# Attention sums moved ahead of weighted values, one batch's projection moved between the other's groups, expert weighing and loads re-ordered, x added on VectorE

## The chip, the cores and the metric

One Trainium2 chip, eight cores, each working alone on two of the sixteen batches with no exchange between them. The metric is the device time of the slowest core, in microseconds (us). The engines are named as in the profile: PE (TensorE), DVE (VectorE), ACT (ScalarE), POOL (GpSimd), SP (the queue that issues nearly all transfers).

## What is computed

For a batch of 128 tokens of width 128, with a context of 77 keys: a layer norm, gated cross-attention with 16 heads of 8, added to x; then a layer norm and a gated mixture of 8 experts (the best 2 weigh in, all are computed), added again.

```python
x = x + tanh(g_xattn) * attn(layernorm(x), ctx)      # rmsnorm on q and k, softmax, @ Wproj
n = layernorm(x)
probs = softmax(n @ Wg + bg)                          # top 2 of 8, renormalised -> combine
for e in range(8):
    h = silu(n @ W1[e] + b1[e]) * (n @ W3[e] + b3[e])
    out = out + combine[..., e:e+1] * (h @ W2[e] + b2[e])
x = x + tanh(g_ffn) * out
```

## The kernel before

The order of every engine's work is written out by hand; engines wait for each other by counting semaphores only. Each core has two batches (b = 0, 1).

**Attention.** Scores are laid out as keys x (heads, tokens) in four groups r of four heads. ACT turns each group of scores into exponentials (`prob`, L364). TensorE then makes, for each batch and group, two blocks of four small products: `weighted(b, r)` (values times probabilities, L772) and `summed(b, r)` (the sums of the probabilities, L779). When a batch has all four sums, DVE takes the reciprocal (L542) and multiplies (L545, `divide`). `attended(b)` (L791) projects the result onto a bank that `centered(b)` (L785, L786) has begun, ACT squares and sums it (L382), POOL takes the power -0.5 (L294), DVE scales (L555, `normed`), `turn_x2` (L795) turns it, and DVE copies it out (L559): this is the normed input of the experts. The projection not centred, with x added to it, also starts the accumulator `acc_ps` of the output: L845 adds x by a product with the identity, L849 the projection. Where a batch's line isn't ready, filler matmuls (`warm`, L714) run.

**Experts.** Work goes in 16 pairs t of hidden blocks, two pairs to an expert e. `up_gate(t)` makes two products of the input into banks (an up half and a gate half), ACT applies silu to the up half (L411), DVE multiplies with the gate half (L638, `hidden`). From expert 1 on, each fp32 product is split in three: weights and inputs in a high and a low part (L702 to L704). The weights' high parts are made by ACT (L326) and the low ones by POOL (L268, `split_lo`); the hidden values' high part by ACT (L422, `high`), the low part by POOL (L307) or DVE (L648, `low`). `down(t)` projects back; TensorE issues `up_gate(t + 3)` ahead of `down(t)`. The first pair of expert e from e = 2 on waits until expert e-2 has been read from its bank (`y_read`), which is done by `weigh(e)` on DVE (L671): times the combine weights, broadcast over all partitions; `add(e)` (L680) then adds it to `acc_ps`. `ADDED` names the pairs t behind whose `hidden(t)` DVE weighs experts 0 to 5.

**The combine weights' way.** DVE routes in eleven small steps; TensorE turns the weights (L935) behind `up_gate(4)`; ACT copies them out behind the third silu and a cast (L437), its fourth silu stands behind that; SP sends them to memory (L249) and loads them back broadcast, expert by expert (L254).

**SP's queue.** The inputs, then 24 loads of 256 KB of expert weights in the order of `LOADS`, each issued when the one three ahead of it has landed; only then the combine weights' way, and the output.

Of the kernel before, what the change touches and what calls it, by code (L numbers as in the profile page):

```python
# [8 lines left out]
NB = BATCHES // CORES  # L9
P = 128  # L10
# [7 lines left out]
EXPERTS = 8  # L18
# [42 lines left out]
WARM = dict(x2=2)  # L61
# [5 lines left out]
LOADS = [(1, 0), (1, 1), (0, 0), (0, 1), (0, 2), (1, 2)] + [(e, k) for e in range(2, EXPERTS) for k in range(NCH)]  # L67
AHEAD = 3
ADDED = (6, 7, 9, 11, 13, 15)
# [16 lines left out]
def build(nc, in_a, in_b, in_g, in_w, c_rows, out):  # L86
# [3 lines left out]
    with ExitStack() as stack:  # L90
# [3 lines left out]
        def sem(name):  # L94
            return stack.enter_context(nc.semaphore(name))
# [60 lines left out]
        den_ps = [bank[1][:, P:2 * P], bank[5][:, 0:P]]  # L156
# [49 lines left out]
        rows_out = sem("rows_out")  # L206
# [28 lines left out]
        @block.sync  # L235
        def _(sp):
            sp.dma_start(a_sb[:, 0:XT_AT], in_a[:, 0:XT_AT]).then_inc(a_in, 16)  # L237
            sp.dma_start(a_sb[:, XT_AT:A_W], in_a[:, XT_AT:A_W]).then_inc(xT_in, 16)  # L238
            sp.dma_start(b_sb[:, :], in_b[:, 0:WP_AT]).then_inc(b_in, 16)  # L239
            for i in range(BLK):  # L240
                sp.dma_start(wp_sb[rows(i), :], in_b[:, WP_AT:B_W].rearrange("(r i d) c -> i r d c", r=ROWG, i=BLK)[i]  # L241
                             ).then_inc(wp_in, 16)
            for n, (e, k) in enumerate(LOADS):
                if n >= AHEAD:
                    ahead_e, ahead_k = LOADS[n - AHEAD]
                    sp.wait_ge(w_in[ahead_e][ahead_k], 16)
                sp.dma_start(w_raw[:, e, piece(k)], in_w[e, :, piece(k)]).then_inc(w_in[e][k], 16)  # L247
            sp.wait_ge(cT_done, 1)
            sp.dma_start(c_rows, cT[:, :]).then_inc(rows_out, 16)  # L249
            sp.wait_ge(rows_out, 16)  # L250
            for e in range(EXPERTS):
                if e >= 2:
                    sp.wait_ge(c_in[e - 2], 16)
                sp.dma_start(cbc[:, e, :], c_rows[e:e + 1, :].to_broadcast([P, T])).then_inc(c_in[e], 16)  # L254
            sp.wait_ge(out_ready, NB)
            sp.dma_start(out, acc[:, :]).then_inc(out_done, 16)
            sp.wait_ge(out_done, 16)

        @block.gpsimd
        def _(pool):  # L260
# [34 lines left out]
            for k in range(2):  # L295
                split_lo(2, k)
# [143 lines left out]
        def _(dve):  # L440
# [96 lines left out]

            def divide(b):
                dve.wait_ge(den_full, b + 1)
                if b == 0:  # L540
                    dve.wait_ge(o_full, 1)
                ve.reciprocal(rden[:, b, :], den_ps[b]).then_inc(rden_done, 1)  # L542
                dve.wait_ge(rden_done, b + 1)
                dve.wait_ge(o_full, b + 1)
                ve.tensor_tensor(oT[:, b, :], o_ps[b], rden[:, b, :], ALU.mult).then_inc(oT_done, 1)  # L545
# [4 lines left out]
            divide(0)  # L550
            divide(1)

# [12 lines left out]

            normed(0)
            x2_copy(0)
# [106 lines left out]
            def add(e):  # L674
                dve.wait_ge(y_read, e + 1)
                if e == 0:
                    dve.wait_ge(base_full, 1)
                else:
                    dve.wait_ge(acc_done, e)
                ve.tensor_tensor(acc_ps if e < EXPERTS - 2 else acc[:, :], acc_ps, yt[:, e % 2, :],  # L680
                                 ALU.add).then_inc(acc_done, 1)

            router_steps(FIRST_STEPS)
            for t in range(PAIRS):
                if t == PAIRS - 1:
                    low(t - 1)
                hidden(t)
                if on_vector(t - 1) and t < PAIRS - 1:
                    low(t - 1)
                if t in ADDED:  # L690
                    weigh(ADDED.index(t))
                    add(ADDED.index(t))

# [5 lines left out]
        def _(pe):  # L699
# [8 lines left out]

            SPARE = bank[0]

            def warm(n, into):

                for _ in range(n):
                    nc.tensor.matmul(into[:, 0:2 * P], filler[:, 0:P], filler[:, 0:2 * P], start=True, stop=True)  # L714
# [62 lines left out]
            def summed(b, r):  # L777
                for i in range(BLK):
                    ins = mm(den_ps[b][rows(i), :], ones[:, rows(r)], probs[:, b, r, cols(i)],  # L779
                             start=(r == 0 and b == 1), stop=(r == ROWG - 1), skip_group_check=True)  # L780
                if r == ROWG - 1:
                    ins.then_inc(den_full, 1)
# [5 lines left out]
            def attended(b):  # L788
                pe.wait_ge(oT_done, b + 1)
                pe.wait_ge(wpc_done, 1)  # L790
                mm(c_ps[b], oT[:, b, :], wpc[:, :], start=False, skip_group_check=True).then_inc(c_full, 1)  # L791

# [33 lines left out]
            summed(0, 0)  # L826
# [5 lines left out]
            less_max(1, range(ROWG))  # L832
            for r in range(1, ROWG):
                pe.wait_ge(probs_done, r + 1)
                weighted(0, r)
                summed(0, r)
            for r in range(ROWG):
                pe.wait_ge(probs_done, nth(1, r) + 1)
                if r == ROWG - 1:
                    centered(0)  # L840
                summed(1, r)
                weighted(1, r)
            attended(0)
            centered(1)
            mm(acc_ps, ident, xT, stop=False, skip_group_check=True)  # L845
            attended(1)
            pe.wait_ge(wpg_done, 1)
            for b in range(NB):
                mm(acc_ps[:, cols(b)], wpg[:, :], oT[:, b, :], start=False, stop=False, skip_group_check=True)  # L849
            turn_x2(0)  # L850
            warm(WARM["x2"], SPARE)

# [22 lines left out]

            def up_gate(t):
# [10 lines left out]
                for m, (dst, full) in enumerate(((up[t], up_full), (gate[t], gate_full))):  # L887
                    if m == 0 and t > 2:
                        pe.wait_ge(silu_done, 2 * before(t) + 2)
                    elif m == 1 and on_vector(t - 3):  # L890
                        pe.wait_ge(low_done, (t - 3 - EP) // 2 + 1)
                    elif m == 1 and t > 2:
                        pe.wait_ge(h_done, 2 * (t - 3) + 2)
                    for k in range(2):
                        c = m * FF + (2 * (t % EP) + k) * P
                        ins = three(dst[:, k * T:(k + 1) * T], w_hi[:, slot(e), c:c + P], w_lo[:, slot(e), c:c + P],
                                    x2h[:, :], x2l[:, :])
                    ins.then_inc(full, 1)
# [29 lines left out]
            for t in range(PAIRS):  # L928
                if t + LAG < PAIRS:
                    up_gate(t + LAG)  # L930
                if t == 1:
                    pe.wait_ge(route_step, ROUTED)
                    pe.wait_ge(silu_done, 6)
                    for b in range(NB):
                        ins = nc.tensor.transpose(cT_ps[:, cols(b)], cw[:, b, :], ident)  # L935
                    ins.then_inc(cT_full, 1)
# [68 lines left out]
```

## Time and profile before

| | us |
|---|---|
| median of 3 runs (70.63 to 70.75) | 70.63 |
| the profiled execution's own time | 70.7 |
| its span on the slowest core (cores 68.0 to 69.1) | 69.1 |
| PE busy in the span | 60.7 |
| ACT / DVE / POOL busy | 45.1 / 43.0 / 39.0 |

The span goes from a core's first to its last instruction; the profiled time has 1.6 us around it. The profile's page is of core 7, the slowest. In the timeline each row is an instruction or a run of like ones with its start and its length; the end of a matmul is modelled, and matmuls overlap: a stream's pace is the distance of the starts. Behind it in brackets stands how long the engine stood idle and what ended that. A run of matmuls of fp32 has two records for each.

### The profile page before, as it was taken

The page shows a single profiled execution, that of the slowest core. Times are in us where ns is not written, and L with a number is a line of the kernel's source. Part 1 is how long each engine was busy: PE and PEld are TensorE (multiplying, and loading weights), DVE is VectorE, ACT ScalarE, POOL GpSimd, SP SyncE. Part 2 cuts the span into 40 slices and gives each one's busy share as a digit, 9 for nine tenths or more (in the row PEclk, how much of TensorE's full clock was granted, in tenths as well). Part 3 has the DMA queues.
Part 4 walks back from the last instruction along what each step waited for, and adds up shares of the span by engine and source line. Part 5 has one row for each costly group of instructions (what it writes and reads, how often), then busy time and mean ns, then how long its engine had stood idle before and what let it go on. Part 6 is the DMA issues. An engine that isn't in the chain of part 4 may idle for free.

```text
span 69.1 us, 1986 instructions; the slowest of 8 cores (68.0 to 69.1 us)
## 1 busy us (share of the span) xinstructions
PE 60.7 (88%) x551; PEld 51.9 (75%) x551; DVE 43.0 (62%) x132; ACT 45.1 (65%) x107; POOL 39.0 (56%) x45
## 2 busy tenths in 40 slices
PE   0799997999999889999997999399999999998910
PEld 0679943246697678999986889299999999997800
DVE  2923697872534642778925767487677786789650
ACT  1648849864590576599959999919888777572000
POOL 4900064700590359967944999999989794700000
PEclk9999999999999999999999999999999999999999
DMA  0763844877878885689971602251415000000002
GB/s 0 173 121 64 284 151 146 235 200 202 204 180 197 237 199 134 159 211 266 158 286 63 160 5 87 69 112 53 142 39 125 5 0 0 0 0 9 0 0 76
DMA packets 5499, 8.21 MB, mean 119 GB/s; under 512 B 744, under 2 KB 2288, under 8 KB 5488
## 3 DMA queue, kind: packets, MB, share of 16 engines
q1 hardware_dynamic: 5344, 8.07, 44.0%
q8 instruction: 5, 0.08, 0.6%
q14 instruction: 6, 0.05, 0.2%
q10 hardware_dynamic: 144, 0.00, 0.1%
HBM read 7.93 MB, written 0.14 MB: 117 GB/s over the span
## 4 chain that ended last, share of the span: by engine, by line
DMA 53%; PE 29%; SPq 8%; DVE 3%; issue 3%; DVEq 0%
DMA w_raw<-in_w 45%; PE bank L702 10%; PE bank L704 9%; PE bank L703 9%; DMA wide<-c_rows 5%; SPq L241 4%; DMA c_rows<-cT 4%; SPq L247 2%; PE bank L707 1%; DVE early L671 1%; DVE wide L638 1%; SPq L239 1%; DVE early L663 1%; SPq L238 1%; SPq L237 1%
## 5 line engine op out<-in xcount | busy, mean ns | idle before, releaser
L268 POOL TENSOR_TENSOR w_lo<-w_raw,w_hi 128x512 fp32r<-128x512 f32 (+1 forms) x21 | 26.0, 1266 | 6.2 <-DVE w_hi L549 4.4
L702 PE MATMUL bank<-x2h,w_hi 128*128 128x256 f32 x56 | 16.1, 288 | 0.5 <-ACT wide L411 0.5
L411 ACT ACTIVATE wide<-bank,b_sb 128x256 f32<-128x256 f32 x32 | 13.4, 471 | 4.7 <-PE bank L704 4.5
L703 PE MATMUL bank<-x2h,w_lo 128*128 128x256 f32 x56 | 15.6, 279 | 0.0
L704 PE MATMUL bank<-x2l,w_hi 128*128 128x256 f32 x56 | 15.6, 279 | 0.0
L702 PEld LDWEIGHTS bank<-x2h,w_hi 128*128 128x128 f32 x56 | 10.6, 188 | 1.2 <-issue 1.2
L326 ACT CAST w_hi<-w_raw 128x512 fp32r<-128x512 f32 (+1 forms) x19 | 11.4, 612 | 0.0
L703 PEld LDWEIGHTS bank<-x2h,w_lo 128*128 128x128 f32 x56 | 10.5, 188 | 0.0
L704 PEld LDWEIGHTS bank<-x2l,w_hi 128*128 128x128 f32 x56 | 10.5, 188 | 0.0
L307 POOL TENSOR_TENSOR hl<-wide,hh 128x512 fp32r<-128x512 f32 (+1 forms) x7 | 7.9, 1141 | 3.8 <-ACT hh L422 3.8
L638 DVE SCALAR_TENSOR_TENSOR wide<-bank,b_sb,wide 128x256 f32<-128x256 f32 x18 | 7.9, 479 | 3.1 <-ACT wide L411 1.8
L702 PE MATMUL bank<-hh,w_hi 128*128 128x256 f32 x26 | 7.6, 292 | 1.4 <-DVE early L671 1.4
L638 DVE SCALAR_TENSOR_TENSOR bank<-bank,b_sb,wide 128x256 f32<-128x256 f32 x14 | 6.2, 487 | 4.1 <-PE bank L704 2.3
L704 PE MATMUL bank<-hl,w_hi 128*128 128x256 f32 x26 | 7.4, 284 | 0.0
L703 PE MATMUL bank<-hh,w_lo 128*128 128x256 f32 x26 | 7.3, 282 | 0.0
L707 PE MATMUL bank<-filler 128*128 128x256 f32 (+1 forms) x12 | 5.2, 589 | 2.2 <-DVE bias_k L458 2.2
L702 PEld LDWEIGHTS bank<-hh,w_hi 128*128 128x128 f32 x26 | 4.9, 190 | 1.9 <-issue 1.8
L364 ACT ACTIVATE wide<-bank 77x512 f32<-77x512 f32 x8 | 4.3, 591 | 2.4 <-PE bank L707 2.4
L707 PEld LDWEIGHTS bank<-filler 128*128 128x128 f32 x12 | 2.9, 259 | 3.5 <-issue 3.1
L648 DVE TENSOR_TENSOR hl<-bank,hh 128x512 fp32r<-128x512 f32 x7 | 4.8, 685 | 0.3 <-ACT hh L422 0.3
L704 PEld LDWEIGHTS bank<-hl,w_hi 128*128 128x128 f32 x26 | 4.9, 189 | 0.0
L703 PEld LDWEIGHTS bank<-hh,w_lo 128*128 128x128 f32 x26 | 4.9, 188 | 0.0
(147 smaller groups left out, 110.2 us busy)
## 6 DMA issues: line engine op xcount, KB each, us to landing
w_raw<-in_w SPq DMA_DIRECT2D x24, 256.0 KB, 3.9
wide<-c_rows SPq DMA_DIRECT2D x8, 128.0 KB, 3.1
a_sb<-in_a SPq DMA_DIRECT2D x1, 270.0 KB, 3.0
a_sb<-in_a SPq DMA_DIRECT2D x1, 128.0 KB, 3.0
out_T<-early SPq DMA_DIRECT2D x1, 128.0 KB, 1.7
b_sb<-in_b SPq DMA_DIRECT2D x1, 116.0 KB, 4.5
wp_sb<-in_b SPq DMA_DIRECT2D x4, 16.0 KB
gates<-in_g ACTq DMA_DIRECT2D x1, 1.0 KB, 3.2
```

The costliest lines, as they stand in the source:

```text
L241: sp.dma_start(wp_sb[rows(i), :], in_b[:, WP_AT:B_W].rearrange("(r i d) c -> i r d c", r=ROWG, i=BLK)[i]).then_inc(wp_in, 16)
L268: nc.gpsimd.tensor_tensor(w_lo[:, slot(e), s], w_raw[:, e, s], w_hi[:, slot(e), s].bitcast(f32), ALU.subtract).then_inc(lo_done[e], 1)
L307: nc.gpsimd.tensor_tensor(hl[:, t % HB, s], hf[:, t % FFB, s], hh[:, t % HB, s].bitcast(f32), ALU.subtract).then_inc(hl_done, units)
L326: nc.scalar.copy(w_hi[:, slot(e), s], w_raw[:, e, s]).then_inc(hi_done[e], 1)
L364: nc.scalar.activation(probs[:, b, r, :], score[b][r][0:KEYS, :], ACT.Exp).then_inc(probs_done, 1)
L411: nc.scalar.activation(hf[:, t % FFB, k * T:(k + 1) * T], up[t][:, k * T:(k + 1) * T], ACT.Silu, bias=b1[:, 2 * t + k:2 * t + k + 1]).then ...
L638: ve.scalar_tensor_tensor(out=gate[t][:, s] if on_vector(t) else hf[:, t % FFB, s], in0=gate[t][:, s], scalar=b3[:, 2 * t + k:2 * t + k + ...
L648: ve.tensor_tensor(hl[:, t % HB, :], gate[t][:, :], hh[:, t % HB, :].bitcast(f32), ALU.subtract).then_inc(low_done, 1)
L702: nc.tensor.matmul(dst, a_hi, b_hi, start=start, stop=False)
L703: nc.tensor.matmul(dst, a_lo, b_hi, start=False, stop=False)
L704: return nc.tensor.matmul(dst, a_hi, b_lo, start=False, stop=stop)
L707: return nc.tensor.matmul(dst, a, b, start=start, stop=stop, **more)
```

## The change

TensorE: all four sums of batch 0 come ahead of its weighted values of groups 1 to 3; batch 1's sums of groups 2 and 3 come ahead of its weighted values of groups 1 to 3; batch 0's centering and projection stand between batch 1's second and third sums, its part of the accumulator and its turn ahead of batch 1's projection. The product with the identity and the two fillers are taken out. The combine weights are turned between the up half and the gate half of pair 4. Batch 0's sums go to another bank.

DVE: reciprocal and product of a batch are two steps, with batch 0's norm scaling ahead of batch 1's product; x is added to the accumulator by a DVE addition behind pair 5; expert 5 is weighed behind pair 14 in place of 15, now ahead of the low part of pair 14.

POOL: a low part of expert 2's weights stands behind each of the two powers, where both stood behind the second.

SP: the three loads of expert 7 are issued behind the broadcasts of experts 1, 2 and 3, out of the list of loads.

```diff
-WARM = dict(x2=2)
-LOADS = [(1, 0), (1, 1), (0, 0), (0, 1), (0, 2), (1, 2)] + [(e, k) for e in range(2, EXPERTS) for k in range(NCH)]
+LOADS = [(1, 0), (1, 1), (0, 0), (0, 1), (0, 2), (1, 2)] + [(e, k) for e in range(2, EXPERTS - 1) for k in range(NCH)]
 AHEAD = 3
-ADDED = (6, 7, 9, 11, 13, 15)
+LAST_LOADS = (1, 2, 3)
+ADDED = (6, 7, 9, 11, 13, 14)
...
-        den_ps = [bank[1][:, P:2 * P], bank[5][:, 0:P]]
+        den_ps = [bank[0][:, P:2 * P], bank[5][:, 0:P]]
...
                 sp.dma_start(cbc[:, e, :], c_rows[e:e + 1, :].to_broadcast([P, T])).then_inc(c_in[e], 16)
+                if e in LAST_LOADS:
+                    load(EXPERTS - 1, LAST_LOADS.index(e))
...
             for b in range(NB):
                 pool.wait_ge(csum_done, b + 1)
                 nc.gpsimd.tensor_tensor(rx[:, b:b + 1], csum[:, b:b + 1], neg_half[:, :], ALU.pow).then_inc(rx_done, 1)
-            for k in range(2):
-                split_lo(2, k)
+                split_lo(2, b)
...
+            def invert(b):
+                dve.wait_ge(den_full, b + 1)
+                ve.reciprocal(rden[:, b, :], den_ps[b]).then_inc(rden_done, 1)
+
             def divide(b):
-                dve.wait_ge(den_full, b + 1)
-                if b == 0:
-                    dve.wait_ge(o_full, 1)
-                ve.reciprocal(rden[:, b, :], den_ps[b]).then_inc(rden_done, 1)
                 dve.wait_ge(rden_done, b + 1)
                 dve.wait_ge(o_full, b + 1)
                 ve.tensor_tensor(oT[:, b, :], o_ps[b], rden[:, b, :], ALU.mult).then_inc(oT_done, 1)
...
-            divide(0)
-            divide(1)
...
+            invert(0)
+            divide(0)
+            invert(1)
             normed(0)
+            divide(1)
             x2_copy(0)
             normed(1)
             x2_copy(1)
...
                 if e == 0:
-                    dve.wait_ge(base_full, 1)
+                    dve.wait_ge(x_added, 1)
...
+            def add_x():
+                dve.wait_ge(base_full, 1)
+                ve.tensor_tensor(acc_ps, acc_ps, xT, ALU.add).then_inc(x_added, 1)
...
+                if t == ADDED[0] - 1:
+                    add_x()
                 if t in ADDED:
...
+            def moved(b):
+                mm(acc_ps[:, cols(b)], wpg[:, :], oT[:, b, :], start=(b == 0), stop=False, skip_group_check=True)
...
             pe.wait_ge(probs_done, 1)
             weighted(0, 0)
-            summed(0, 0)
...
             less_max(1, range(ROWG))
+            for r in range(ROWG):
+                pe.wait_ge(probs_done, r + 1)
+                summed(0, r)
             for r in range(1, ROWG):
-                pe.wait_ge(probs_done, r + 1)
                 weighted(0, r)
-                summed(0, r)
-            for r in range(ROWG):
-                pe.wait_ge(probs_done, nth(1, r) + 1)
-                if r == ROWG - 1:
-                    centered(0)
-                summed(1, r)
+            pe.wait_ge(probs_done, nth(1, 0) + 1)
+            summed(1, 0)
+            weighted(1, 0)
+            pe.wait_ge(probs_done, nth(1, 1) + 1)
+            summed(1, 1)
+            centered(0)
+            attended(0)
+            pe.wait_ge(probs_done, nth(1, 2) + 1)
+            summed(1, 2)
+            pe.wait_ge(probs_done, nth(1, 3) + 1)
+            summed(1, 3)
+            for r in range(1, ROWG):
                 weighted(1, r)
-            attended(0)
             centered(1)
-            mm(acc_ps, ident, xT, stop=False, skip_group_check=True)
+            pe.wait_ge(wpg_done, 1)
+            moved(0)
+            turn_x2(0)
             attended(1)
-            pe.wait_ge(wpg_done, 1)
-            for b in range(NB):
-                mm(acc_ps[:, cols(b)], wpg[:, :], oT[:, b, :], start=False, stop=False, skip_group_check=True)
-            turn_x2(0)
-            warm(WARM["x2"], SPARE)
+            moved(1)
...
+            def turn_weights():
+                pe.wait_ge(route_step, ROUTED)
+                pe.wait_ge(silu_done, 6)
+                for b in range(NB):
+                    ins = nc.tensor.transpose(cT_ps[:, cols(b)], cw[:, b, :], ident)
+                ins.then_inc(cT_full, 1)
...
                 for m, (dst, full) in enumerate(((up[t], up_full), (gate[t], gate_full))):
+                    if m == 1 and t == EP + 2:
+                        turn_weights()
...
-                if t == 1:
-                    pe.wait_ge(route_step, ROUTED)
-                    pe.wait_ge(silu_done, 6)
-                    for b in range(NB):
-                        ins = nc.tensor.transpose(cT_ps[:, cols(b)], cw[:, b, :], ident)
-                    ins.then_inc(cT_full, 1)
```

## Rows read from the trace of the kernel before

**Rows 1.** Cores' view: span and mean granted TensorE clock.

```profile
core 0: 69.0 us, clock 1.000
...
core 7: 69.1 us, clock 1.000
```

**Rows 2.** Timeline, core 7: start, us, engine, line, operation xcount [idle before <-releaser].

```profile
20.16 0.96 DVE L542 RECIPROCAL rden<-bank 128x128 f32<-128x128 f32 x1 [1.88 <-PE bank L707]
...
37.89 0.41 SPq L249 DMA_DIRECT2D c_rows<-cT  x1
...
44.20 0.42 DVE L671 TENSOR_TENSOR early<-bank,wide 128x256 f32<-128x256 f32 x1 [0.78 <-DMA wide<-c_rows]
...
44.87 0.36 PE L702 MATMUL bank<-hh,w_hi 128*128 128x256 f32 x1 [1.04 <-DVE early L671]
```

**Rows 3.** Timeline, core 0, the attention stage's second half.

```profile
19.20 0.43 PE L707 MATMUL bank<-wide,va 77*32 77x128 f32 x8
...
20.92 0.96 DVE L542 RECIPROCAL rden<-bank 128x128 f32<-128x128 f32 x1 [1.88 <-PE bank L707]
...
21.62 0.40 PE L707 MATMUL bank<-wide,va 77*32 77x128 f32 x8
...
21.96 0.49 PE L707 MATMUL bank<-center,a_sb 128*128 128x128 f32 x2
...
22.49 0.43 PE L707 MATMUL bank<-wide,ones 77*32 77x128 f32 x8
...
23.06 0.96 DVE L542 RECIPROCAL rden<-bank 128x128 f32<-128x128 f32 x1 [0.71 <-PE bank L707]
...
23.07 0.49 PE L707 MATMUL bank<-wpc,oT 128*128 128x128 f32 x2
...
23.39 0.39 PE L707 MATMUL bank<-center,a_sb 128*128 128x128 f32 x2
...
24.19 0.29 DVE L545 TENSOR_TENSOR oT<-bank,rden 128x128 f32<-128x128 f32 x1 [0.17 <-DVE rden L542]
...
24.73 0.46 PE L707 MATMUL bank<-wpc,oT 128*128 128x128 f32 x2 [0.29 <-DVE oT L545]
...
24.83 0.35 DVE L555 TENSOR_SCALAR xn<-bank,rx 128x128 f32<-128x128 f32 x1 [0.35 <-POOL rx L294]
```

**Rows 4.** Timeline, core 0, around expert 2's first down-projection.

```profile
43.18 1.31 POOL L307 TENSOR_TENSOR hl<-wide,hh 128x512 fp32r<-128x512 f32 x1
...
44.09 0.41 DVE L671 TENSOR_TENSOR early<-bank,wide 128x256 f32<-128x256 f32 x1
...
44.76 0.35 PE L702 MATMUL bank<-hh,w_hi 128*128 128x256 f32 x1 [0.17 <-issue]
```

**Rows 5.** Chain of waits, core 7: start us, us, what.

```profile
45.23 0.12 PE bank L703
```

**Rows 6.** Timeline, core 0, the turn of the combine weights.

```profile
34.27 0.87 ACT L411 ACTIVATE wide<-bank,b_sb 128x256 f32<-128x256 f32 x2
...
36.04 0.38 PE L935 MATMUL bank<-ident_sb,cw 128*8 128x128 f32 x2
...
36.51 0.36 ACT L437 COPY cT<-bank 8x256 f32<-8x256 f32 x1 [0.86 <-PE bank L935]
...
37.74 0.36 PE L702 MATMUL bank<-x2h,w_hi 128*128 128x256 f32 x1 [0.46 <-ACT wide L411]
```

**Rows 7.** Timeline, core 0, the last pairs.

```profile
60.93 0.68 DVE L648 TENSOR_TENSOR hl<-bank,hh 128x512 fp32r<-128x512 f32 x1
...
63.26 0.41 DVE L671 TENSOR_TENSOR early<-bank,wide 128x256 f32<-128x256 f32 x1
...
63.85 0.43 DVE L680 TENSOR_TENSOR bank<-bank,early 128x256 f32<-128x256 f32 x1 [0.17 <-DVE early L671]
...
63.93 0.36 PE L702 MATMUL bank<-hh,w_hi 128*128 128x256 f32 x1 [0.38 <-DVE early L671]
```

**Rows 8.** The page's part 2: granted TensorE clock in 40 slices, in tenths.

```profile
PEclk9999999999999999999999999999999999999999
```

More of the change, by code:

```diff
@@ L205, in build @@
         y_read, acc_done, out_ready = (sem(n) for n in ("y_read", "acc_done", "out_ready"))
-        rows_out = sem("rows_out")
+        rows_out, x_added = sem("rows_out"), sem("x_added")
         c_in = [sem(f"c_in{e}") for e in range(EXPERTS)]
@@ L242, in _, with load @@
                              ).then_inc(wp_in, 16)
+            def load(e, k):
+                sp.dma_start(w_raw[:, e, piece(k)], in_w[e, :, piece(k)]).then_inc(w_in[e][k], 16)
             for n, (e, k) in enumerate(LOADS):
@@ L246, in _ @@
                     sp.wait_ge(w_in[ahead_e][ahead_k], 16)
-                sp.dma_start(w_raw[:, e, piece(k)], in_w[e, :, piece(k)]).then_inc(w_in[e][k], 16)
+                load(e, k)
             sp.wait_ge(cT_done, 1)
@@ L707, in mm @@
                 return nc.tensor.matmul(dst, a, b, start=start, stop=stop, **more)
[L709 to L714, printed above, removed]
             def hold(widths, into):
@@ L779, in summed @@
                     ins = mm(den_ps[b][rows(i), :], ones[:, rows(r)], probs[:, b, r, cols(i)],
-                             start=(r == 0 and b == 1), stop=(r == ROWG - 1), skip_group_check=True)
+                             start=(r == 0), stop=(r == ROWG - 1), skip_group_check=True)
                 if r == ROWG - 1:
```

## The prediction

> **What bounds the kernel now.** I read the cores first. The profiled execution's slowest core is core 7 with 69.1 us, but core 0 stands at 69.0 [rows 1], and the two are slow for different reasons. Core 7 has its first reciprocal of the attention stage at 20.16 us [rows 2], core 0 at 20.92 [rows 3]: core 0 is 0.76 us behind by then. Later core 7 loses a stretch that core 0 doesn't. Its third expert's down-projection stands 1.04 us for the vector engine, and the vector engine had stood 0.78 us for the broadcast of the combine weights [rows 2]; on core 0 the same matmul has 0.17 us of idle time [rows 4]. 1.04 - 0.17 = 0.87, less 0.76 is 0.1: just the difference of the two spans. So a wait that only core 7 has is worth at most 0.1 us to the time, and the sum must be made on core 0.
>
> Then the chain of waits, only to see what it is made of: from 45 us on it is expert matmuls at 0.12 us each, one behind another (over a hundred such rows) [rows 5]. TensorE is the bound wherever it isn't made to wait, so what counts is each gap in it, in order of time. On core 0 behind the attention stage there are three: before the up half of pair 5 at 37.74, 0.46 us, for ScalarE [rows 6]; before the first down-projection of expert 2 at 44.76 [rows 4]; and near the end before the down-projection at 63.93, 0.38 us, for VectorE's weighing of expert 5 [rows 7]. In the attention stage what ends last is batch 1's line: sums, reciprocal, product, projection, norm, turn; all the dense expert work stands behind its turn.
>
> **Part 1: the turn of the combine weights, inside the fourth up/gate.** Before, the transposes start at 36.04, the copy of them on ScalarE waits 0.86 us for them and starts at 36.51, the fourth pair's activation follows it, and the matmul at 37.74 waits for that [rows 6]. Moved ahead of the gate half they pass 6 matmuls of 0.12 us [rows 5], 0.71 us. The transposes need the third activation, which ends at 34.27 + 0.87 = 35.14 [rows 6]; TensorE would reach them at 36.04 - 0.71 = 35.33, so they are hardly held. ScalarE's copy, its activation, and TensorE's matmul move by about 0.68. I take 0.65; the bounds are 0.46 (the idle time alone [rows 6]) and 0.71.
>
> **Part 2: the down-projection at 44.76.** It is held by two things that end together: POOL's low part ends at 43.18 + 1.31 = 44.49, the weighing at 44.09 + 0.41 = 44.50 [rows 4]. Both hang from ScalarE's activations, through an unbroken run of work, so both move with part 1 by 0.68, TensorE by 0.65. The gap stays but for some 0.04. The addition of x now sits on VectorE between pairs 5 and 6, where it waited for ScalarE; it is an addition of 128x256 in a bank such as takes 0.43 [rows 7]. If that cover were gone it would hold the weighing, and TensorE, by up to 0.43. Bounds for this part: -0.3 (the gap is cut where POOL and VectorE run ahead) to +0.43.
>
> **Part 3: the loads of expert 7 behind the broadcasts.** On core 7 the combine weights leave for memory at 37.89 [rows 2]; on core 0 the copy ends at 36.51 + 0.36 = 36.87 [rows 6], 36.11 in core 7's time. So SP held them 1.78 us, with weight loads ahead of them in its queue. Three loads fewer stand there now. Core 7's wait of 0.87 should go, but by the cores' comparison this is worth 0.1 us only, already in the choice of core 0. What is queued behind: each moved load is issued at once behind a broadcast, the next broadcast waits for one two before it, and expert 7's casts are the last on ScalarE's list. I put it at nothing on core 0; bounds 0 to +0.87 if the broadcasts come late there.
>
> **Part 4: the weighing of expert 5 one pair earlier.** Before: the low part of pair 13 starts at 60.93 (0.68), the weighing at 63.26 (0.41), its addition at 63.85 (0.43, 0.17 behind the weighing), TensorE at 63.93, which is 0.26 behind the weighing's end of 63.67 [rows 7]. Now the weighing follows pair 13's low part: starts near 61.54 (these start some 0.08 ahead of the recorded end of their forerunner), ends 61.95; addition 62.12 to 62.55; low part of pair 14, same 0.68, 62.47 to 63.15. The last low part is now what TensorE waits for, and 63.15 + 0.26 = 63.41. Gain 63.93 - 63.41 = 0.52. Bounds: 0.38 (the idle time) and 0.67 (no wait at all, TensorE following its last matmul).
>
> **Part 5: the attention stage.** A block (four small products) takes (21.62 - 19.20)/11 = 0.22 [rows 3]. From 19.20 before: six blocks, six more, the centering of batch 0 at 21.96, then batch 1's last sums at 22.49; its reciprocal starts 0.57 later at 23.06, its product at 24.19, TensorE takes it at 24.73 [rows 3]. Now, from the same 19.20: four sums (one of them, batch 0's first, used to sit in an earlier hole and costs its 0.22 here) end at 20.08, so batch 0's reciprocal begins at 19.86 + 0.57 = 20.43 + 0.05 for the switch of operands, 20.48, against 20.92; product 21.61 to 21.90. Six blocks follow to 21.40, the centering (0.53 [rows 3]) to 21.93 or, with the 0.12 it had of waiting, 22.05. Batch 0's projection, now ahead of batch 1's last two sums, waits for 21.90 + 0.25 = 22.15 and takes 0.32 (23.07 to 23.39 [rows 3]): 22.47. Two sums: the last starts at 22.71, against 22.49. One block fewer and one projection more come to +0.10, the wait for the product +0.12. Batch 1's reciprocal: 23.28 to 24.24. Now batch 0's norm scaling (0.35) stands on VectorE ahead of batch 1's product; its factor is there (before, 24.83 - 23.07 = 1.76 behind the projection [rows 3], now 23.91), so it runs 24.16 to 24.51, half of it in the hole of 0.17 that the product had, and the product starts at 24.43 instead of 24.19. +0.24, and batch 1's projection and turn with it. POOL's split (some 1.3, a part of expert 2's weights) now stands between the two powers: from 23.9 to 25.2, and the second power is asked for some 1.2 behind batch 1's projection, near 26: not held, with under 1 us of cover, beyond which the line would wait for all that is over. The turn and first work of batch 0 come about 0.7 earlier, but batch 1's turn is the last in, so TensorE merely idles longer before it, over 1 us. The matmul that added x and the two fillers are gone, but they lay where TensorE waited anyway: nothing. I take +0.24; bounds -0.1 (one block fewer, projection hidden) and +0.5 (every new wait breaking the loading ahead, some 0.12 each).
>
> **Sum on core 0:** 0.65 + 0.04 + 0.52 - 0.24 = 0.97; 69.0 - 0.97 = 68.03. The other cores have the same steps from earlier fronts, so core 0 stays the slowest. What lies around the span was 70.7 - 69.1 = 1.6: 69.6; the median of the runs is 0.07 below the profiled one, hence 69.55.
>
> **The rivals.**
> (a) The attention stage pays instead of costing: batch 1's line comes up to 0.3 earlier than I have it (the projection hides beside the small blocks and the norm scaling slips behind the product). 69.0 to 69.3. For it: all these prices are of blocks that overlap; against: VectorE's order is fixed by the code.
> (b) An expert wait is only replaced: x's addition, the broadcasts, or a held transpose cost 0.3 to 0.8 of the gain: 69.8 to 70.4. For it: POOL is without a break around 44 us. Against: the runs of work start 0.68 earlier.
> (c) The slower side: TensorE's clock. The change takes two filler matmuls away and opens an idle stretch of over 1 us before batch 1's turn. If the clock fell there from 2.4 to 1.2 GHz, every expert matmul of 0.12 [rows 5] would take 0.24; a dozen of them, one pair, costs 1.4 us and eats the gain of 1.1, so this decides from about ten matmuls on; at some seventeen it gives 71.5. Against it: the granted clock is 9 (90% or more) in all forty slices, through the opening waits and through core 7's gap of 1.04 [rows 2, 8].
> The Trainium skill, "TensorE: Matmul & The Clock Gate", Part 1, has the throttled clock as the default, with activity releasing it and idleness bringing it back; that speaks against taking fillers out, and by it the time would be (c)'s. The trace shows no fall at a gap as long.
> (d) The change does nothing that counts: part 1's gap reopens at the next wait and the tail's moves to the last projection. 70.6.
>
> **How the numbers follow.** Forecast (69.3 to 69.8) 0.62; (a) 0.14; (b) 0.13; (d) 0.04; (c) 0.07. The 80% range takes the forecast, all of (a) and half of (b): 69.0 to 70.15. About 0.2% (0.14 us) is what a measurement can tell from no change. Faster: 0.62 + 0.14 + 0.13 = 0.89; same: 0.04; slower: 0.07.
>
> **What would show it.** Right: the wait for ScalarE near 37 gone on all cores; at 44 still a gap of some 0.2 on the cores, and core 7's long one gone; the last gap cut from 0.38 to about nothing; batch 1's turn about 0.24 later, though batch 0's is earlier. Wrong: batch 1's turn earlier or over 0.5 later; a granted clock below 9 behind it; a broadcast as the releaser of a weighing; a front so unlike the one before, on the slowest core, that the sum starts from another place.

## The result, and the profile after

| | before | after |
|---|---|---|
| median, us | 70.69 (4 runs, 70.63 to 70.81) | 71.4 (4 runs, 71.2 to 71.62) |
| profiled execution: time, slowest span | 70.7, 69.1 | 71.2, 69.4 |
| the rest around that span | 1.6 | 1.8 |

The ratio is 1.0089 with a 95% interval of 1.006 to 1.0117: 0.9% slower, where 69.55 us and faster was forecast. Ratios leave out runs over 1.5% above their kernel's fastest and runs in which one die is slower at a lower clock. The cores' view of after, which answers to [rows 1]:

```profile
core 0: 69.4 us, clock 0.970
...
core 5: 68.3 us, clock 1.000
```

Seven cores end at 68.3 or earlier, core 0 at 69.4, and core 0 alone has a low mean clock. The page of after, core 0, shows where, in the line that was all nines before [rows 8]:

```profile
PEclk9999999999559999999999999999999999999997
```

Two slices, 17.4 to 20.8 us, are at half speed. The windows of core 0 of after (stretch; busy us of PE, PEld, DVE, ACT, POOL with their instructions; then granted clock, DMA share, GB/s) and its timeline there, with VectorE's copy of batch 1's turned maxima and batch 1's turn:

```profile
17.00:17.50 0.50, 0.39 (x9) 0.21 (x5) 0.05 (x1) 0.42 (x1) 0.00 (x0) 0.95 0.74 107
17.50:18.00 0.50, 0.50 (x4) 0.28 (x8) 0.39 (x2) 0.50 (x2) 0.00 (x0) 0.50 0.70 238
18.00:19.00 1.00, 1.00 (x12) 0.27 (x4) 0.57 (x2) 0.16 (x1) 0.62 (x1) 0.50 0.61 129
...
20.00:21.00 1.00, 1.00 (x24) 0.93 (x25) 0.00 (x0) 1.00 (x3) 0.92 (x1) 0.57 0.85 258
21.00:22.00 1.00, 1.00 (x46) 1.00 (x42) 0.45 (x1) 1.00 (x3) 0.00 (x0) 1.00 0.75 203
```

```profile
16.67 0.43 PE L718 MATMUL bank<-wide,va 77*32 77x128 f32 x8
17.20 0.30 PE L835 MATMUL bank<-ident_sb,m_t 128*128 128x128 f32 x1
17.43 2.00 PE L718 MATMUL bank<-q_blk,kn 32*77 32x512 f32 x8
17.61 0.29 DVE L540 CAST mS<-bank 128x128 fp32r<-128x128 f32 x1 [0.55 <-PE bank L835]
18.43 1.50 PE L718 MATMUL bank<-mS,pick 32*77 32x128 f32 x16
19.86 1.54 PE L718 MATMUL bank<-wide,ones 77*32 77x128 f32 x32
...
28.30 0.30 PE L802 MATMUL bank<-ident_sb,xn 128*128 128x128 f32 x1 [1.09 <-DVE xn L556]
```

The same stretch of before, core 0, in the timeline (here too the copy of the maxima, batch 1's turn at 26.95, and then the issue of the output):

```profile
17.07 0.43 PE L707 MATMUL bank<-wide,va 77*32 77x128 f32 x8
17.31 0.40 PE L707 MATMUL bank<-wide,ones 77*32 77x128 f32 x8
17.64 0.33 PE L829 MATMUL bank<-ident_sb,m_t 128*128 128x128 f32 x1
17.90 1.10 PE L707 MATMUL bank<-q_blk,kn 32*77 32x512 f32 x8
...
18.08 0.29 DVE L536 CAST mS<-bank 128x128 fp32r<-128x128 f32 x1 [0.62 <-PE bank L829]
...
26.95 0.30 PE L795 MATMUL bank<-ident_sb,xn 128*128 128x128 f32 x1
...
66.98 0.34 SPq L256 DMA_DIRECT2D out_T<-early  x1
```

Before, TensorE had batch 0's first sums between its first weighted values and the turn of batch 1's maxima. The change moved that block behind the turn, and a hole is left: busy 0.39 of the 0.5 us to 17.50. On core 0 the clock fell there from 2.4 to 1.2 GHz until about 20.9: the score matmuls take 2.00 us instead of 1.10, and batch 1's turn comes 10.69 us behind the copy of the maxima, where the other seven cores have 9.08 or 9.09. A fall costs its core 1.60 us.

Which core falls changes: in the four runs of after 6 of 32 core runs fell, at least one in each, to spans of 69.4 to 69.8; no other core was above 68.5.

A core that doesn't fall shows the rest. Core 5 of after copies the maxima at 18.08 like core 0 of before, so the two can be laid side by side. It has the same hole, and its clock held:

```profile
17.50:18.00 0.50, 0.39 (x9) 0.24 (x9) 0.03 (x1) 0.45 (x1) 0.00 (x0) 1.00 1.01 221
```

Its timeline, to be held against [rows 3] (attention), [rows 6] (36.03), [rows 4] (44.27) and [rows 7] (from 60.45):

```profile
18.08 0.29 DVE L540 CAST mS<-bank 128x128 fp32r<-128x128 f32 x1 [0.55 <-PE bank L835]
...
20.41 0.96 DVE L544 RECIPROCAL rden<-bank 128x128 f32<-128x128 f32 x1 [1.38 <-PE bank L718]
...
22.09 0.46 PE L718 MATMUL bank<-wpc,oT 128*128 128x128 f32 x2
...
23.26 0.96 DVE L544 RECIPROCAL rden<-bank 128x128 f32<-128x128 f32 x1 [1.43 <-PE bank L718]
...
24.14 0.25 DVE L556 TENSOR_SCALAR xn<-bank,rx 128x128 f32<-128x128 f32 x1
24.39 0.29 DVE L549 TENSOR_TENSOR oT<-bank,rden 128x128 f32<-128x128 f32 x1
...
27.16 0.30 PE L802 MATMUL bank<-ident_sb,xn 128*128 128x128 f32 x1 [1.09 <-DVE xn L556]
...
36.03 0.36 ACT L441 COPY cT<-bank 8x256 f32<-8x256 f32 x1 [0.18 <-PE bank L891]
...
44.27 0.35 PE L713 MATMUL bank<-hh,w_hi 128*128 128x256 f32 x1 [0.17 <-issue]
...
60.45 0.68 DVE L653 TENSOR_TENSOR hl<-bank,hh 128x512 fp32r<-128x512 f32 x1
61.04 0.42 DVE L676 TENSOR_TENSOR early<-bank,wide 128x256 f32<-128x256 f32 x1
...
65.87 0.34 SPq L261 DMA_DIRECT2D out_T<-early  x1
```

The attention stage loses 0.21 (turn at 27.16 for 26.95), the experts gain 1.32 (65.87 - 27.16 = 38.71 for 40.03); the waits near 37 and near 63 are gone. The output leaves 1.11 earlier, yet the span is only 69.0 - 68.3 = 0.7 shorter: behind the issue of the output lie 68.3 - 65.87 = 2.43 for 2.02. The transfers of that stretch, 66 to 70 us in 40 slices, core 5 of after:

```profile
DMA  0000001699620000000000000002000000000000
...
q14 instruction: 1, 0.01, 0.7%
```

and core 0 of before:

```profile
DMA  0000000000000000004998200000000000000000
...
q1 hardware_dynamic: 144, 0.13, 9.4%
```

After, one transfer on an instruction queue stands alone near 68.7, behind the output; before has none there. It comes 0.4 us behind the span's end of 68.3, on the other cores 0.3 to 0.7 behind theirs, so nothing in the span waited for it. Over all cores the stretch from the issue of the output to the end of the span is 1.98 to 2.27 before and 2.43 to 2.64 after.

### The profile page after: what moved, and what is told of

Read it like the earlier page. It is cut to its first block, busy times and chain, and to the rows that moved or that the text cites. A ratio compares the mean times of both kernels' runs of the same rounds, so it can differ in the third digit from the quotient of the medians.

```text
span 69.4 us, 1977 instructions; the slowest of 8 cores (67.5 to 69.4 us)
## 1 busy us (share of the span) xinstructions
PE 61.8 (89%) x547; PEld 52.8 (76%) x547; DVE 43.1 (62%) x133; ACT 45.1 (65%) x107; POOL 38.9 (56%) x45
## 4 chain that ended last, share of the span: by engine, by line
PE 88%; issue 3%; DVE 3%; POOL 1%; ACT 0%; DVEq 0%; ACTq 0%; POOLq 0%
PE bank L718 43%; PE bank L713 15%; PE bank L715 14%; PE bank L714 14%; POOL rx L299 1%; PE bank L756 1%; PE bank L802 1%; DVE filler L457 1%; DVE early L668 1%; DVE xn L556 1%; PE bank L835 0%; ACT csq L386 0%; DVE early L663 0%; PE bank L891 0%; DVE eps_w L459 0%
```

## The experiments

Three marks are nearly the same on all cores of a kernel, so I read each kernel by them: A, from the copy of batch 1's maxima to batch 1's turn (before 8.87, after 9.09); B, from that turn to the issue of the output (40.03, 38.7); C, from there to the end of the span. To them comes D, time less slowest span. A "fall" is a core with a mean clock under 0.985. Some cores leave the marks without a fall: A is up to 0.8 longer on single cores (9.65 on core 4 of e12, 9.87 on core 0 of e2, both with a stall of TensorE in batch 1's sums for which the profile shows no cause), and B is up to 0.9 longer on cores where a broadcast comes late.

**Is the moved block the cause, and does work in the hole hold the clock?** e1 fills the hole with one fp32 filler, e2 moves only that block in the kernel before, e3 puts the removed fillers back at their old place instead (rival (c)'s place).

```diff
 # e1: after, and           # e5: one 128x256 filler in place of hold(...)
             weighted(0, 0)
+            pe.wait_ge(max_done[1], 1)
+            hold((P,), bank[5])
             pe.wait_ge(probs_done, 2)
 # e2: before, and
             weighted(0, 0)
-            summed(0, 0)
...
             less_max(1, range(ROWG))
+            summed(0, 0)
 # e3: after, and, before batch 1's turn
             moved(1)
+            for _ in range(2):
+                nc.tensor.matmul(bank[0][:, 0:2 * P], filler[:, 0:P], filler[:, 0:2 * P], start=True, stop=True)
```

> The changed kernel with one filler product (fp32, 128x128, two records, some 0.22 us, into a bank that is written anew behind it) put where batch 0's first sums used to stand, ahead of the turn of batch 1's maxima. Theory H: the clock of one or more cores falls at 17.5 us in the changed kernel because TensorE does less there since the sums left; the filler brings the work back. Then no core shows a clock of 0.97, the slowest span is some 68.3 to 68.6 and the time 69.7 to 70.0, ratio to before 0.987 to 0.99. Theory F (the fillers taken out ahead of batch 1's turn are the cause): the falls stay, 71.2 to 71.6. Theory S (chance, a state of the chip): falls on some core in about as many runs as in the changed kernel.

e1: 70.37 us (12 runs, 70.08 to 70.54), ratio 0.9947 (0.9917 to 0.9977). No fall in 96 core runs. My range (69.7 to 70.0) was missed by 0.4: D stayed at 1.84, and the filler holds the turn back by 0.12 (VectorE waits 0.67 us for it, not 0.55).

> The kernel before with one edit: batch 0's first sums leave the hole ahead of the turn of batch 1's maxima and stand behind batch 1's scores. Theory H: one or more cores fall to 0.64 of the clock or so for some 3.4 us from 17.5 on, cost about 1.6 on that core; and 0.22 for the block that is on the path now; slowest span 70.3 to 70.9, time 72.0 to 72.6, ratio 1.02 to 1.027. Theories F and S: no falls beyond those of before; 0.22 slower, 70.9.

e2: 71.94 (4 runs, 71.03 to 72.09), ratio 1.0109 (1.0003 to 1.0215). Three of four runs have a fall, 4 of 32 cores. The time is just below my 72.0 to 72.6 and the ratio well below my 1.02 to 1.027. In the trace A is 9.09 on five cores that don't fall (9.33 and 9.87 on two more) and 10.70 where it falls: the moved block alone brings both the 0.22 and the falls. Core 6 of e2, windows:

```profile
17.00:17.50 0.50, 0.39 (x9) 0.14 (x1) 0.18 (x1) 0.29 (x1) 0.00 (x0) 1.00 0.65 164
17.50:18.00 0.50, 0.50 (x5) 0.23 (x8) 0.27 (x2) 0.50 (x2) 0.00 (x0) 0.78 0.83 303
18.00:19.00 1.00, 1.00 (x12) 0.28 (x4) 0.69 (x3) 0.28 (x1) 0.50 (x1) 0.50 0.68 121
```

> The changed kernel with the two filler products (128x256) back ahead of batch 1's turn. Theory H: nothing changes, a core at 0.97 in every run, 71.2 to 71.6, ratio 1.007 to 1.012. Theory F: the falls are gone, 69.7 to 70.0.

e3: 71.59 (71.54 to 71.66), a fall in all four runs, 6 of 32 cores, in the kept trace at 17.5 to 21 as in after. The fillers taken out are not the cause.

**How small may the guard be?** e5 has a single 128x256 filler in the hole.

> The changed kernel with one short filler product (fp32r, 128x256, one record, 0.12 us) where the first one had the fp32 filler of two records. Theory H (the clock falls for want of TensorE's work ahead of the turn of batch 1's maxima): half the work back, so fewer falls than the changed kernel's 4 runs in 4, if any, and batch 1's maxima turned up to 0.1 earlier than with the long filler: 70.1 to 70.4 in runs without a fall. If the falls had gone with the first filler by chance, they are back here in about every run, 71.2 to 71.6.

e5: 70.23 (69.99 to 70.51), ratio 0.992 (0.9875 to 0.9965), no fall in 32. Timeline, core 0:

```profile
17.01 0.42 PE L718 MATMUL bank<-wide,va 77*32 77x128 f32 x8
17.36 0.39 PE L834 MATMUL bank<-filler 128*128 128x256 f32 x1
17.59 0.27 PE L837 MATMUL bank<-ident_sb,m_t 128*128 128x128 f32 x1
```

**The experts' part without the attention order** (e4), with the same filler in the hole behind the first sums (e6), and the tail's edit alone (e12).

```diff
 # e4: before, and
-ADDED = (6, 7, 9, 11, 13, 15)
+ADDED = (6, 7, 9, 11, 13, 14)
 # ... and the loads of expert 7 and turn_weights() as in the change
 # e6: e4, and
             summed(0, 0)
+            pe.wait_ge(max_done[1], 1)
+            warm(1, bank[5])
 # e12: before with the ADDED line alone
```

> The kernel before with only the edits behind the attention stage: combine weights turned inside pair 4, expert 5 weighed behind pair 14, expert 7's loads behind the broadcasts. x is still added by the product with the identity. All theories: no falls. The sum for these edits was 1.21 on a core without the long wait; the changed kernel's trace has 1.34 (from batch 1's turn to the issue of the output 38.69 against 40.03). So 69.3 to 69.5, ratio 0.981 to 0.983. If the clock falls here too, theory H is wrong.

e4: 70.09 (69.6 to 71.01), ratio 0.9884 (0.981 to 0.9958), above my 69.3 to 69.5. B is 38.69 in the old attention order too. One core of 32 fell (71.01), though the sums are in their old place. I had written that a fall here would refute the theory, and in its strict form it does: core 7 fell with TensorE busy all through the half microsecond ahead.

```profile
17.00:17.50 0.50, 0.50 (x17) 0.28 (x9) 0.15 (x1) 0.32 (x1) 0.00 (x0) 1.00 1.02 217
17.50:18.00 0.50, 0.50 (x5) 0.29 (x8) 0.23 (x2) 0.50 (x2) 0.00 (x0) 0.72 0.58 184
```

The hole is not the only way to a fall; it makes one more likely.

> The kernel before with the edits behind the attention stage, and one short filler behind batch 0's first sums, which stay where they were. Theory H: no core at 0.97 (without the filler it was one core run in 32, and five in 136 with the kernel before), batch 1's turn 8.87 to 9.0 behind the copy of its maxima, 38.7 from there to the issue of the output; 69.4 to 69.8, ratio 0.982 to 0.987. Theory S (chance alone): a fall in about one run in four.

e6: 70.03 (6 runs, 69.83 to 70.09), ratio 0.9885 (0.9851 to 0.9919), no fall in 48, A 8.87, B 38.7. Above my range (69.4 to 69.8) again; C, not looked at then, is 2.5.

> The kernel before with one edit, expert 5 weighed behind pair 14 in place of 15. The prediction had 0.52 for it. From batch 1's turn to the issue of the output 40.03 in the kernel before on a core without the long wait, so 39.51 here; the rest of the 1.33 that all expert edits gave, 0.8, is then the turn of the weights and what follows it.

e12: B 39.42, 0.1 below my 39.51, so the earlier weighing gives 0.61 of the 1.34. The other 0.73 is by subtraction the turn of the weights with the moved loads; e18 below says that it is the turn. C is 2.0. (One run.)

**Another attention order.** e7 keeps batch 0's first sums in the hole and puts batch 1's sums ahead of its weighted values; e8 and e11 add fillers.

```diff
 # e7: after, with
+            summed(0, 0)                    # ahead of the turn of the maxima
...
+            for r in range(ROWG - 1):
+                summed(1, r)
+            weighted(1, 0)
+            weighted(1, 1)
+            summed(1, 3)
+            weighted(1, 2)
+            weighted(1, 3)
+            centered(0)
+            attended(0)
 # VectorE: both products ahead of normed(0); POOL: both powers ahead of the splits
 # e8: e7, and hold((P,), bank[5]) in the first hole
 # e11: e7 without its added semaphore, one 128x256 filler in the first hole, 4 ahead of and 3 behind turn_x2(0)
```

> All of the change but its attention order: batch 0's first sums stay in the hole, batch 1's four sums all come ahead of its last weighted values and of batch 0's projection, VectorE does both batches' products before any norm scaling, POOL does both powers before splits. Worked out from the changed kernel's and the one before's rows: batch 1's last sums 0.8 earlier, its reciprocal then bound by batch 0's product, its turn 8.1 behind the copy of its maxima in place of 9.09 (changed) and 8.87 (before). Time 68.8 to 69.2 in runs without a fall, ratio 0.973 to 0.979; falls in about a quarter of the runs as in the kernel before, then 70.4. If what holds batch 1's turn is not its sums, 8.8 to 9.1 and 69.4 to 69.7.

e7: 71.13 (69.71 to 71.24); A 8.48 and B 38.97, a line 1.45 shorter than before, and yet three of four runs have a fall, 5 of 32 cores. The one run without (69.71) misses my 68.8 to 69.2 as well: A was to be 8.1, and falls were to come in a quarter of the runs. The fall now lies later. Core 3, timeline and windows:

```profile
23.73 0.39 PE L721 MATMUL bank<-oT,wpg 128*128 128x128 f32 x2
24.71 0.30 PE L805 MATMUL bank<-ident_sb,xn 128*128 128x128 f32 x1 [0.59 <-DVE xn L559]
25.55 0.68 PE L721 MATMUL bank<-x,w_raw 128*128 128x128 f32 x4 [0.54 <-DVE x L563]
```

```profile
26.00:27.00 1.00, 1.00 (x12) 0.93 (x10) 0.29 (x1) 0.48 (x2) 1.00 (x2) 1.00 0.66 207
27.00:28.00 1.00, 1.00 (x7) 0.96 (x6) 0.43 (x3) 0.65 (x2) 0.72 (x2) 0.62 0.68 131
28.00:29.00 1.00, 1.00 (x6) 1.00 (x6) 0.83 (x5) 0.79 (x2) 1.00 (x1) 0.50 0.92 287
```

> The same with the long filler (fp32, 128x128, two records) behind batch 0's first sums. Theory H: no falls at all, at the price of some 0.1 to 0.2 for the turn of the maxima coming later: 69.0 to 69.4 in every run, ratio 0.975 to 0.981.

e8: 71.58 (70.22 to 71.7), falls in six of seven runs, 10 of 56 cores, in the kept trace near 27. I had expected none: a guard in the first hole does nothing for the second.

> Batch 1's sums first as in the seventh and eighth runs, where the fall had moved to 27 us behind a second hole ahead of batch 0's turn: now four short fillers ahead of that turn, three behind it, one short filler behind batch 0's first sums, and no extra semaphore. Theory H (a fall follows a hole in TensorE's work, wherever it lies): no falls in 40 or more core runs, batch 1's turn 8.5 behind the copy of its maxima, slowest span 67.8 to 68.3, and with 1.6 outside 69.4 to 69.8. If falls go on at 27, the fillers don't count as work or the cause there is another: 71.0 to 71.4.

e11: 70.69 (12 runs, 69.92 to 75.78), ratio 0.9953 (0.9902 to 1.0005), above my 69.4 to 69.8, A 8.49, B 38.95, D 1.89 to 1.98. Fillers at the second hole hold the clock there: e7 and e8 have 15 falls in 88 core runs, e11 one in 96, and that one is of another size (mean clock 0.926, span 73.8). The interval includes 1, so e11 isn't shown to be faster than before.

**Where do the 0.2 us of D come from?** D is 1.49 to 1.67 in every kernel but those that have x added on VectorE, where it is 1.75 to 1.99. From e13 to e17 each kernel was run once (e14 twice). e9 drops the new semaphore from e5, e10 adds an unused one to e6; e13 is e6 with x added on VectorE in place of the product; e14 is e5 with the product back; e15 is e6 with POOL's order of the change; e16 is e6 without product and without addition (the output lacks x); e17 is e6 with both (x is in it twice).

```diff
 # e13, e17: e6, and                      # e13, e16: e6, and
+    if t == ADDED[0] - 1:
+        add_x()
-            mm(acc_ps, ident, xT, stop=False, skip_group_check=True)   # e13, e16; back in e14
```

> The changed kernel with the short filler as in the fifth run, and the semaphore that the change adds (x_added) taken out: the addition of x counts up base_full to 2 in its place. Every kernel built on the changed one has had 1.80 to 1.93 us between its slowest span and its time, every one built on the kernel before 1.55 to 1.62. Theory Q: what lies outside the span grows with the extra semaphore (27 declaring lines aside, it is the only thing set up that is new). Then 1.6 here, and the time 70.0 instead of 70.23. Rival: the 0.22 come from how the first or last instructions stand; then 1.84 stays and 70.2.

> The sixth run's kernel (expert edits on the kernel before, short filler) with one semaphore allocated that nothing uses. Theory Q: time less slowest span goes from 1.61 to about 1.83 if allocating is what counts, and the time from 70.03 to 70.25; if it stays at 1.61 an unused one is free, and only the ninth run can tell of a used one.

e9 keeps D at 1.80 to 1.90, e10 has 1.57 to 1.62 (70.16 us; 69.97 to 70.38): it isn't the semaphore. The 11 runs of e9 have a median of 73.49 us, because in six of them two or four cores have a mean clock of 0.89 to 0.90 and spans of 71.3 to 72.9. That is another fall than the one studied here (0.97); the kernel before had cores at 0.76 to 0.93 in three of its 23 runs beside it. The other five runs have 70.32 to 70.86 and no fall.

> The experts' part of the change with the guard filler of e6, and x added on VectorE (as the change does) in place of TensorE's product with the identity. The question is the 0.2 us of time that the changed kernel has outside its span (1.80 to 1.97 for it and its kin, 1.55 to 1.62 for those that keep the old attention order). If it goes with the addition on VectorE or the missing product: time less slowest span about 1.85. If it goes with the attention order: about 1.6. The line inside the span as in e6: issue of the output 38.7 behind batch 1's turn.

> The change with e5's small filler, the product of the identity and x put back on TensorE and no addition on VectorE. If the 0.2 us outside the span go with the addition on VectorE: time less slowest span about 1.6. If with the attention order or POOL's: about 1.85. The product lies where TensorE waits for batch 1's line, so batch 1's turn stays 9.1 to 9.2 behind the copy of its maxima.

> e6 with one edit: POOL's first split stands between its two powers, as in the change. If the 0.2 us outside the span go with POOL's order: time less slowest span about 1.85; otherwise about 1.6. Inside the span nothing: batch 1's turn 8.9 behind the copy of its maxima, since the split ends before the second power is asked for.

e13: D 1.93 (71.53 us); e14: 1.65 (70.35 in its profiled run; the other, 73.31, has two cores at 0.90); e15: 1.61 (70.11). So it isn't the attention order or POOL's, and it is x's addition or the missing product. My expectation for e13 had B at 38.7; it is 39.08. For e15 it had A at 8.9; it is 9.00 on all cores. There POOL's second power starts with no idle time behind the moved split, so the split holds batch 1's line by 0.13; in after POOL stands idle 1.06 us ahead of that power.

> e6 without TensorE's product of the identity and x and with no addition on VectorE either: the output lacks x. It parts e13's two edits. If the time outside the span goes with the missing product: time less slowest span about 1.9 (e13 has 1.93). If with the addition on VectorE: about 1.6. Inside the span: 38.7 from batch 1's turn to the output if e13's 39.08 came from the addition; 39.1 if from the missing product.

> e6 with both: the product of the identity and x stays on TensorE, and VectorE's addition of x stands behind pair 5 as well, so the output has x twice. If the time outside the span goes with the addition: about 1.9. If with the missing product: about 1.6. Inside the span 39.1 from batch 1's turn to the output if the addition takes the cover there, 38.7 if it doesn't.

e16: D 1.60, B 38.7 (70.9 us); e17: D 1.94, B 39.1 (70.64). The instruction on VectorE brings both. Inside the span it holds the weighing in the old attention order (core 0 of e17, below); in after, with the same addition, the same matmul has 0.17 us of idle time and B is 38.7.

```profile
44.29 0.36 PE L712 MATMUL bank<-hh,w_hi 128*128 128x256 f32 x1 [0.52 <-DVE early L675]
```

And e16 shows what the product with the identity did, which I had costed at nothing. Cores' view, timeline and windows of core 0:

```profile
core 0: 69.3 us, clock 0.975
...
core 2: 69.3 us, clock 0.975
```

```profile
24.92 0.49 PE L711 MATMUL bank<-wpc,oT 128*128 128x128 f32 x2 [0.83 <-DVE oT L549]
```

```profile
24.50:25.00 0.50, 0.08 (x1) 0.11 (x2) 0.17 (x1) 0.22 (x1) 0.41 (x1) 1.00 1.29 270
25.00:25.50 0.50, 0.50 (x4) 0.50 (x5) 0.35 (x1) 0.00 (x0) 0.00 (x0) 0.72 0.81 254
25.50:26.00 0.50, 0.50 (x4) 0.50 (x4) 0.00 (x0) 0.49 (x3) 0.00 (x0) 0.50 0.78 188
```

With it gone TensorE stands 0.83 us before batch 1's projection, and three of eight cores fall there, one of eight in e13; with it and the same filler (e6, e10, e15, e17, e18) none in 128. In the new order e1 and e5 lack the product too and had no fall, so this holds for the old order alone.

**Which edit lengthens the end?** C is 2.43 to 2.76 in every kernel with the experts' part, 1.96 to 2.27 in before, e2 and e12. e18 is e6 with the three loads back in their old place.

```diff
 # e18: e6, and
+LOADS = ... for e in range(2, EXPERTS) ...
-                if e in last_loads:
```

> e6 with the three loads of expert 7 back in their old place, ahead of the broadcasts. In every kernel with the experts' part (both edits: weights turned early, loads behind the broadcasts) the span ends 2.43 to 2.76 behind the issue of the output; in the kernel before, e2 and e12 it is 1.96 to 2.27, and only the former show one transfer on the instruction queue behind the output. If the moved loads bring it: no such transfer, 2.0 to 2.25 here. If the earlier turn of the weights does: transfer there, 2.45 to 2.75. The line up to the output: 38.7 behind batch 1's turn, and 0.4 to 0.9 more on a core whose broadcasts come late. No fall of the clock, since the filler is in. By the loads 69.6 to 69.9, by the turn 69.9 to 70.3.

e18: 69.52 us (4 runs, 69.03 to 69.86; before beside it 70.68), ratio 0.9848 (0.978 to 0.9916), no fall in 32. C is 1.97 to 2.23, and no instruction transfer stands behind the output. B is 38.65 to 38.79, on one core 39.23. So the moved loads gave nothing in B once the weights' turn was early, and cost some 0.45 at the end. By its ratio e18 beats both kernels; against e6 the intervals overlap, so only C shows that step. The time is a little under my 69.6 to 69.9.

## Why the prediction was wrong

**Parts 1, 2 and 4 (the experts): right.** 0.65 + 0.04 + 0.52 = 1.21 was forecast, B shows 1.34; the tail gave 0.61 for 0.52 (e12). The gap at 44 stayed at 0.17, those near 37 and 63 went, as forecast. The addition of x, with its bound of +0.43, cost nothing inside the span of after; in the old attention order it costs 0.4 (e17).

**Part 5 (attention): its size right, its edge wrong.** 0.24 forecast, 0.22 measured, and core 5 has batch 1's reciprocal at 23.26 and its product at 24.39, where 23.28 and 24.43 stood. But e2 shows that the moved block makes all of it; the interleaving nets to nothing. I took the block as "one block more here, 0.22", and never asked what was left where it had been, although I wrote that it sat "in an earlier hole". That is the step that failed: it was priced as a load at its new place only, and its old place was where it kept TensorE at work. Without that work 6 of 32 core runs fell, 1.60 us each, at least one core in each of the four runs: 1.1 of the time (69.4 against 68.3).

**Rival (c): the mechanism happened, at another place, with a chance of 0.07.** I tied it to the removed fillers and to the idle time before batch 1's turn. That gap came as forecast (1.09) and the clock held; e3 shows the fillers don't matter. The evidence against it was misread: that the clock was nine through gaps of over 1 us [rows 2, 8] said nothing of a hole elsewhere. How often it falls depends on what fills the hole: in after, e2 and e3 16 of 96 core runs fell; with a filler in it (e1 and e5 in the new order, e6, e10 and e18 in the old one) 0 of 240. In between is the kernel before, whose hole holds the sums: 15 of its 496 core runs beside the experiments have a mean clock of 0.976, and e4 has one fall in 32. So falls were there before the change, at some 3%, and the page of one execution didn't show them; where those of before lie, no trace shows. By "TensorE: Matmul & The Clock Gate", Part 1, of the Trainium skill, idleness brings the throttled clock back; the trace agrees in direction (0.50 behind the hole), but the length of one idle stretch did not decide here: the clock fell behind 0.11 us of idle time (and once, in e4, behind none in the windows), and not behind 1.09.

**Part 3 (loads): costed at nothing, it costs 0.45.** The bound I gave was for late broadcasts, and those came late on one core (core 3, weighing 0.44 us behind the broadcast, TensorE 0.69). The cost is at the end of the span, which the sum took as fixed. No run shows what makes the end longer.

**The time around the span: taken as 1.6, it is 1.8,** through x's addition on VectorE, for which only the inside of the span was priced.

Together on the profiled execution: forecast span 68.03; experts and attention 0.14 better, the end 0.41 longer: 68.3, core 5; the fall, on a core whose front was 0.47 earlier, makes it 69.4; with 1.8 around it 71.2, where 69.6 was summed. The range missed because it left (c) out. But even with the clock held it would have been tight: e5 has 70.23 and e1 70.37, above 70.15, because the end and the surroundings of the span were taken as fixed.

## What to carry to other kernels

When a block of matmuls is moved, price its old place as well as its new one: look at what TensorE does there without it, and if a small hole opens in a stretch of small matmuls, try one filler in it. Count falls over many core runs of the kernel before too: a single profile can miss them, and on eight cores a chance of one in six per core is a fall in nearly every run. A product that "lies where TensorE waits anyway" may be what holds the clock (e16). And take a sum to the end of the time, not of the work: compare what lies behind the output's issue and around the span in both kernels.

## What the runs showed that I had not expected

- The clock falls by chance, core by core: at the same hole core 0 fell and core 5 (busy 0.39 of 0.5 as well) did not, and one 128x256 filler decides. What makes the one core fall and not the other is open. A fall costs 1.6 us in the scores, 0.9 to 1.0 from 25 us on (A 9.74 to 9.88 for 8.87 in e13 and e16), 1.65 from 27 us on (B 40.62 for 38.97 in e7).
- Where three loads are issued sets how long the span lasts behind the output's issue: 0.45 us (e6 against e18). A transfer on the instruction queue goes with it, but on all cores of all 16 traces of kernels with the moved loads it lies 0.2 to 0.8 us behind the span's last instruction, so it isn't what the span waits for. Why the end is longer is open.
- One more VectorE instruction adds 0.3 us outside the span (e17 1.94, e16 1.60, one run each; over all kernels 1.75 to 1.99 against 1.49 to 1.67). Why is open.
